# Sixteen-head attention: three PSUM banks for the scores and three for the shared ring, instead of two and four

## The chip, the cores and the metric

One NeuronCore of a Trainium2 chip runs the whole program in one launch. The metric is the device time of an execution in microseconds (us); of several executions the median counts, and less is better. Engines are named as in the profile: PE (TensorE matmul), PEld (TensorE weight load), DVE (VectorE), ACT (ScalarE), POOL (GpSimd), SP (SyncE, which issues DMAs here).

## What is computed

Eight residual sublayers run one after the other on x of 4 x 512 x 256: four cross attentions and four feed-forward layers in turn. The change touches the third only, the attention with 16 heads of 64 (`L1_xattn`). The reference for it, shortened:

```python
x = x + _L1_xattn_ref(_layernorm(x, axis=-1), ctx_768, Wq, Wk, Wv, Wo, bo)
...
q = x @ Wq            # 256 -> 16 heads of 64
k = context @ Wk      # 192 -> 16 heads of 64
v = context @ Wv
...
sim = jnp.einsum('bhid,bhjd->bhij', q, k) * SCALE
attn = jax.nn.softmax(sim, axis=-1)
out = jnp.einsum('bhij,bhjd->bhid', attn, v)
...
return out @ Wo + bo
```

## The kernel before, in words

**Units and slots.** `wide_head_attention` (L449) cuts the attention into 256 units: 4 batches x 16 heads x 4 blocks of 128 queries, each against all 512 keys of its batch. A unit's chain goes through four engines: PE multiplies the scores (L671 and L672, a matmul with the high and one with the low part of K), DVE takes the row maximum (L803), ACT the exponential with the row sum (L742), DVE the reciprocal of the sum (L808), POOL scales the row by it (L591), PE turns the 128 x 512 probabilities in four pieces (L678), ACT copies the turned tile as its high part (L734), DVE subtracts to get the low part (L798), and PE multiplies both parts with V (L694).

**The order is written out by hand.** Each engine runs one loop over slots and works in that order alone. In slot i PE turns unit i-5, multiplies the scores of unit i, does half a pair's product with V (of unit i-10), and then the slot's extras. DVE's slot i is: a piece of the next batch's layer norm (`prepare`), in every fourth slot the sum of two partial outputs (L815), the maximum of unit i, the reciprocal of unit i-2, the taking of the extras of slot i-1, and the low part of turned unit i-5. ACT's slot i is: the merge of a head (every fourth), the keeping of the extras of slot i-1, the exponential of unit i-1, and the high part of turned unit i-5.

**Extras.** Eight units are a packet (two heads). In slots 1, 3 and 5 of a packet PE projects Q, K and V of the next one (L622, L622, L630; in the text Q, K and V, with the slot's number). Every 32 slots four output projections (L641, in the text O) fall into slots 12, 14, 16 and 18 of 32, the first time at slot 44. In slots 41 and 43 of the first three batches two turned tiles of normalised x follow the projection (L649, X). A batch has 64 slots. In slots 20 to 47 of each of the first three batches DVE also prepares the next batch (L833 to L854): this stretch is called the preparing stretch here.

**Banks.** PSUM has eight banks. Scores of unit u lie in bank u modulo S_SETS (2). Turned probabilities and extras share a ring of four banks, T_BANKS, in the order in which PE writes them: item number n lies in bank n modulo 4. Two banks hold the products with V. Two waits of PE follow from it, the first ahead of the scores (L668), the second ahead of a ring item (L608):

```python
                if u >= S_SETS:
                    pe.wait_ge(exped, u - S_SETS + 1)
...
                if at[item] >= NT:
                    pe.wait_ge(ring_free, at[item] - NT + 1)
```

So the scores of unit u wait until ACT has exponentiated unit u-2, and a ring item waits until DVE has read the item four places earlier. A turned unit leaves its bank with L798, Q with the two halves of L771, K with those of L779, V with L787, an output with L793, X with L784. A wait before the first matmul of a group holds everything that PE has behind it.

Of the kernel before, what the change touches and what calls it, by code (L numbers as in the profile page):

```python
# [448 lines left out]
def wide_head_attention(nc, k, wq, wk, wv, wo, bo, results):  # L449
# [5 lines left out]
    P_UNITS = 2 * BT  # L455
    UNITS, PACKETS = BATCH * heads * BT, BATCH * CHUNKS
    GROUP = 4
    S_SETS, T_BANKS, O_BANKS = 2, [2, 3, 4, 5], [6, 7]
    NT = len(T_BANKS)
    PROBS, PAIR, LAG = 5, 2, 5  # L460
    MIX_LAG = LAG + PAIR + 3
# [2360 lines left out]
def build(nc, a, out):  # L2822
    with ExitStack() as ctx:
# [67 lines left out]
        def L1_xattn(w):  # L2891
            wide_head_attention(nc, k, w["Wq"], w["Wk"], w["Wv"], w["Wo"], w["bo"], results_of())
# [52 lines left out]
```

## Time and profile before

| | us |
|---|---|
| median of 3 executions | 3255.44 (3250.62 to 3258.41) |
| the profiled execution's own time | 3252.41 |
| its span in the profile | 3251.0 |
| first score matmul of the stage, from the span's start | 569.8 |
| last score matmul of the stage | 1181.4 |
| last output product of the stage taken by DVE | 1198.4 |
| PE, DVE, ACT, POOL busy over the whole span | 83%, 72%, 57%, 40% |
| granted TensorE clock over the span | 0.907 |

The stage that the change touches is about a fifth of the span. The profile gives each instruction's start and length, what ended the idle time before it, and the granted clock in a stretch (1.00 is 2.4 GHz, 0.50 is 1.2 GHz). Matmuls overlap one another and their ends are modelled, so PE's pace is read from the starts: in the rows below, the distance from one start to the next is what PE needs or waits. DVE instructions overlap by up to 0.1 us in the same way when neither waits.

### The profile page before, as it was taken

The numbers are of one execution on the slowest core, as the hardware profiler recorded it, in microseconds if no ns is written. First come the engines' busy times: TensorE is split into PE (matmuls) and PEld (weight loads), VectorE is DVE, ScalarE is ACT, GpSimd is POOL, SyncE is SP. The second block draws the span as 40 slices with busy tenths as digits, with TensorE's granted clock in tenths as the row PEclk, the third lists the DMA queues.
The fourth block names the chain that finished last, engine by engine and source line by source line (L and its number), as shares of the span: only waits on it lengthen the run. The fifth ranks groups of instructions, "written<-read, shape, count | busy, mean of one in ns | idle before, by whom it ended". The sixth has DMA issues, their size and how long they took to land. (4 is left out here: it accounts for less than half of the span.)

```text
span 3251.0 us, 52485 instructions
## 1 busy us (share of the span) xinstructions
PE 2690.5 (83%) x17556; PEld 2295.1 (71%) x17564; DVE 2350.0 (72%) x4993; ACT 1863.2 (57%) x3896; POOL 1293.0 (40%) x1162
## 2 busy tenths in 40 slices
PE   7749995899999984899569999999437967999936
PEld 4439995677777763899558888888416955888823
DVE  5425664888888873566568888888685755999978
ACT  1116773777777750677347777777133425899923
POOL 0056884532323225688642222222105635444500
PEclk9959997999999995899789999999658988999968
DMA  4016663100000011666400000000014534333010
GB/s 129 26 53 224 223 222 113 44 24 14 17 14 14 14 33 49 210 219 223 142 26 15 15 15 15 15 19 11 26 51 142 129 63 92 65 79 72 8 42 23
DMA packets 174151, 238.10 MB, mean 73 GB/s; under 512 B 27248, under 2 KB 135016, under 8 KB 173952
## 3 DMA queue, kind: packets, MB, share of 16 engines
q1 hardware_dynamic: 149152, 198.23, 20.9%
q0 software_dynamic: 12288, 25.31, 3.2%
q10 hardware_dynamic: 12512, 12.06, 1.1%
q8 instruction: 107, 1.75, 0.2%
q14 instruction: 92, 0.75, 0.1%
HBM read 172.68 MB, written 45.56 MB: 67 GB/s over the span
## 5 line engine op out<-in xcount | busy, mean ns | idle before, releaser
L591 POOL TENSOR_SCALAR probs<-probs,inv 128x512 f32<-128x512 f32 x256 | 178.5, 697 | 407.6 <-DVE inv L808 407.2
L2486 ACT ACTIVATE banks<-banks,bias 128x256 f32<-128x256 f32 (+1 forms) x432 | 191.8, 477 | 253.9 <-PE banks L2408 253.9
L2561 DVE CAST a_hi<-banks 128x512 fp32r<-128x512 f32 x248 | 171.0, 689 | 227.8 <-ACT banks L2486 226.7
L1050 POOL TENSOR_SCALAR probs<-probs,inv 128x1088 f32<-128x1088 f32 x128 | 150.1, 1173 | 460.0 <-DVE inv L1344 460.0
L1528 POOL TENSOR_SCALAR probs<-probs,inv 128x512 f32<-128x512 f32 x256 | 177.5, 694 | 200.9 <-DVE inv L1752 200.9
L803 DVE TENSOR_REDUCE neg_max<-banks 128x1 f32<-128x512 f32 x256 | 175.2, 684 | 83.2 <-PE banks L672 82.0
L1323 DVE TENSOR_TENSOR probsT_lo<-banks,probsT_hi 128x512 fp32r<-128x512 f32 (+1 forms) x320 | 201.3, 633 | 16.1 <-ACT probsT_hi L1243 8.8
L742 ACT ACTIVATE probs<-banks,neg_max 128x512 f32<-128x512 f32 x256 | 176.2, 688 | 46.2 <-DVE neg_max L803 44.4
L1664 ACT ACTIVATE probs<-banks,neg_max 128x512 f32<-128x512 f32 x256 | 178.1, 696 | 18.6 <-DVE neg_max L1747 18.2
L1747 DVE TENSOR_REDUCE neg_max<-banks 128x1 f32<-128x512 f32 x256 | 173.4, 678 | 19.8 <-PE banks L1588 16.5
L1243 ACT ACTIVATE probsT_hi<-banks 128x512 fp32r<-128x512 f32 (+1 forms) x320 | 169.4, 554 | 17.5 <-PE banks L1170 13.6
L2563 DVE TENSOR_TENSOR a_lo<-banks,a_hi 128x512 fp32r<-128x512 f32 x248 | 171.5, 691 | 8.5
L1170 PE MATMUL banks<-ident,probs 128*128 128x128 f32 x1152 | 168.2, 273 | 10.5 <-POOL probs L1050 10.5
L798 DVE TENSOR_TENSOR probsT_lo<-banks,probsT_hi 128x512 fp32r<-128x512 f32 x256 | 173.6, 679 | 2.6 <-ACT probsT_hi L734 0.5
L1742 DVE TENSOR_TENSOR probsT_lo<-banks,probsT_hi 128x512 fp32r<-128x512 f32 x256 | 171.0, 668 | 0.7 <-ACT probsT_hi L1656 0.7
L1170 PEld LDWEIGHTS banks<-ident,probs 128*128 128x128 f32 x1152 | 137.5, 141 | 47.8 <-issue 15.6
L1656 ACT ACTIVATE probsT_hi<-banks 128x512 fp32r<-128x512 f32 x256 | 154.3, 603 | 28.5 <-PE banks L1595 28.5
L734 ACT ACTIVATE probsT_hi<-banks 128x512 fp32r<-128x512 f32 x256 | 151.5, 593 | 24.0 <-PE banks L678 23.9
L2351 POOL TENSOR_TENSOR w_lo<-xT,w_hi 128x1024 fp32r<-128x1024 f32 x52 | 124.9, 2404 | 87.9 <-ACT w_hi L2450 87.9
L1327 DVE TENSOR_REDUCE main_max<-banks 128x1 f32<-128x1024 f32 x128 | 155.4, 1214 | 4.2 <-PE banks L1159 4.1
L1595 PE MATMUL banks<-ident,probs 128*128 128x128 f32 x1024 | 154.5, 273 | 0.4 <-DVEq L1705 0.4
L678 PE MATMUL banks<-ident,probs 128*128 128x128 f32 x1024 | 153.9, 272 | 0.6 <-DVE q_both L771 0.5
(433 smaller groups left out, 9732.1 us busy)
## 6 DMA issues: line engine op xcount, KB each, us to landing
first_raw<-in_L_ffn_W SPq DMA_DIRECT2D x32, 1024.0 KB, 7.1
xT<-in_L_ffn_W SPq DMA_DIRECT2D x30, 1024.0 KB, 6.1
first_raw<-in_L_ffn_fc_w SPq DMA_DIRECT2D x24, 1024.0 KB, 7.1
xT<-in_L_ffn_fc_w SPq DMA_DIRECT2D x22, 1024.0 KB, 6.2
rows<-sorted_x SPq DMA_DIRECT2D x46, 256.0 KB, 2.7
sorted_y<-y ACTq DMA_DIRECT2D x46, 256.0 KB, 3.2
k_hi<-k_hi SPq DMA_DIRECT2D x64, 128.0 KB, 2.4
k_hi<-k_hi SPq DMA_DIRECT2D x32, 256.0 KB, 3.5
```

The lines of the kernel that those rows point to most:

```text
L591: pool.tensor_scalar(probs[:, u % PROBS, :], probs[:, u % PROBS, :], inv[:, u % 8:u % 8 + 1], 1.0, ALU.mult, ALU.mult).then_inc(normed, 1)
L742: act.activation(probs[:, u % PROBS, :], k.ps[:, u % S_SETS, :], ACT.Exp, bias=neg_max[:, u % 8:u % 8 + 1], accum_out=den[:, u % 8:u % 8 + ...
L798: dve.tensor_tensor(pT_lo[to], k.ps[:, bank_of(("turn", u)), :].rearrange("p (t q) -> p t q", q=P), pT_hi[to].bitcast(F32), ALU.subtract). ...
L803: dve.tensor_reduce(neg_max[:, u % 8:u % 8 + 1], k.ps[:, u % S_SETS, :], AX.X, ALU.max, negate=True).then_inc(maxed, 1)
L1170: mm = pe.transpose(k.ps[:, bank_of(item), cols], probs[:, v % PROBS, t * P:(t + 1) * P], k.ident[:])
L1323: dve.tensor_tensor(pT_lo[to], src, pT_hi[to].bitcast(F32), ALU.subtract).then_inc(ring_free, 1)
L1528: pool.tensor_scalar(probs[:, u % PROBS, :], probs[:, u % PROBS, :], inv[:, u % 8:u % 8 + 1], 1.0, ALU.mult, ALU.mult).then_inc(normed, 1)
L1664: act.activation(probs[:, u % PROBS, :], k.ps[:, u % S_SETS, :], ACT.Exp, bias=neg_max[:, u % 8:u % 8 + 1], accum_out=den[:, u % 8:u % 8 + ...
L1742: dve.tensor_tensor(pT_lo[to], k.ps[:, bank_of(("turn", u)), :].rearrange("p (t q) -> p t q", q=P), pT_hi[to].bitcast(F32), ALU.subtract). ...
L1747: dve.tensor_reduce(neg_max[:, u % 8:u % 8 + 1], k.ps[:, u % S_SETS, :], AX.X, ALU.max, negate=True).then_inc(maxed, 1)
L2486: op = act.activation(up_of, up_of, act_fn, bias=bias[:, u, f:f + 1])
L2563: dve.tensor_tensor(a_lo[g % RING][:, :EACH * B], up_of, a_hi[g % RING][:, :EACH * B].bitcast(F32), ALU.subtract).then_inc(split_done, 1)
```

## The change

The scores get three banks (0, 1, 2), and the ring three (3, 4, 5):

```diff
     GROUP = 4
-    S_SETS, T_BANKS, O_BANKS = 2, [2, 3, 4, 5], [6, 7]
+    S_SETS, T_BANKS, O_BANKS = 3, [3, 4, 5], [6, 7]
     NT = len(T_BANKS)
```

`NT` becomes 3. Every instruction of every engine stays, in the same order on its engine; bank numbers and the values of PE's two waits change. The scores of unit u now wait for the exponential of unit u-3, and a ring item for the reading of the item three places earlier. In the order as built a single row of PE gains a wait, at the stage's very beginning, where the fourth ring item was free to start. The names: xT and wq are normalised x turned and the weights of Q, k_hi and k_lo the parts of K.

```order
 L671 MATMUL banks<-k_hi,q_both 128x512
 L672 MATMUL banks<-k_lo,q_both 128x512
-L622 MATMUL banks<-xT,wq 128x512 x2
-L671 MATMUL banks<-k_hi,q_both 128x512 [waits exped_9]
+L622 MATMUL banks<-xT,wq 128x512 [waits ring_free_9]
+L622 MATMUL banks<-xT,wq 128x512
+L671 MATMUL banks<-k_hi,q_both 128x512
 L672 MATMUL banks<-k_lo,q_both 128x512
 L671 MATMUL banks<-k_hi,q_both 128x512 [waits exped_9]
```

Nothing moved: the second packet's Q now waits for the ring, and the scores of unit 2 no longer wait. Everywhere else the same rows wait on the same semaphores, for other values.

## Rows read from the trace of the kernel before

**Rows 1.** Windows: length, busy PE, PEld, DVE, ACT, POOL; clock, DMA share, GB/s.

```profile
697.70:741.00 43.30, 41.92 (x271) 34.83 (x270) 37.88 (x78) 34.82 (x79) 13.89 (x21) 1.00 0.08 19
773.60:826.00 52.40, 46.91 (x290) 37.28 (x289) 50.96 (x119) 38.56 (x85) 15.63 (x22) 1.00 0.07 16
```

**Rows 2.** Waits, 589 to 1182 us: total us, times, longest.

```profile
PE banks L671 <- ACT probs L742: 24.6, 61, 0.8
```

**Rows 3.** Timeline, PE, a packet without outputs: start, length, in brackets idle before.

```profile
725.31 1.88 PE L622 MATMUL banks<-xT,wq 128*128 128x512 f32 x4
727.03 0.60 PE L678 MATMUL banks<-ident,probs 128*128 128x128 f32 x4
...
728.41 0.60 PE L678 MATMUL banks<-ident,probs 128*128 128x128 f32 x4
729.28 0.50 PE L671 MATMUL banks<-k_hi,q_both 128*128 128x512 f32 x1 [0.28 <-ACT probs L742]
...
730.32 1.88 PE L622 MATMUL banks<-ctxT,wk 96*128 96x512 f32 x4
...
735.33 1.95 PE L630 MATMUL banks<-wv,ctxT 96*128 96x128 f32 x16
```

**Rows 4.** Timeline, DVE, the same packet: a maximum, the taking of Q and of K.

```profile
728.13 0.69 DVE L803 TENSOR_REDUCE neg_max<-banks 128x1 f32<-128x512 f32 x1 [0.72 <-PE banks L672]
...
729.05 1.39 DVE L771 TENSOR_TENSOR q_both<-banks,q_both 64x512 fp32r<-64x512 f32 x2
...
733.82 1.37 DVE L779 TENSOR_TENSOR k_lo<-banks,k_hi 64x512 fp32r<-64x512 f32 x2
```

**Rows 5.** Timeline, PE and DVE, the stretch with outputs, slots 13 and 19 of 32.

```profile
751.17 1.37 DVE L779 TENSOR_TENSOR k_lo<-banks,k_hi 64x512 fp32r<-64x512 f32 x2
...
752.49 0.60 PE L678 MATMUL banks<-ident,probs 128*128 128x128 f32 x4
...
768.36 1.39 DVE L771 TENSOR_TENSOR q_both<-banks,q_both 64x512 fp32r<-64x512 f32 x2
...
769.44 0.60 PE L678 MATMUL banks<-ident,probs 128*128 128x128 f32 x4
```

**Rows 6.** Timeline, PE, a preparing stretch: K27, then Q41, turn, K43, O44, turn.

```profile
789.19 1.88 PE L622 MATMUL banks<-ctxT,wk 96*128 96x512 f32 x4
...
823.53 1.88 PE L622 MATMUL banks<-xT,wq 128*128 128x512 f32 x4
...
827.06 0.60 PE L678 MATMUL banks<-ident,probs 128*128 128x128 f32 x4
...
829.15 1.98 PE L622 MATMUL banks<-ctxT,wk 96*128 96x512 f32 x4 [0.46 <-DVE q_both L771]
...
832.79 1.89 PE L641 MATMUL banks<-wo,oT 128*128 128x256 f32 x8
834.71 0.63 PE L678 MATMUL banks<-ident,probs 128*128 128x128 f32 x4
```

**Rows 7.** Timeline, DVE, the same stretch.

```profile
789.07 1.39 DVE L771 TENSOR_TENSOR q_both<-banks,q_both 64x512 fp32r<-64x512 f32 x2
...
793.09 0.67 DVE L803 TENSOR_REDUCE neg_max<-banks 128x1 f32<-128x512 f32 x1
...
819.44 0.66 DVE L787 TENSOR_TENSOR v_both<-banks,v_both 128x512 fp32r<-128x512 f32 x1
...
826.79 0.69 DVE L803 TENSOR_REDUCE neg_max<-banks 128x1 f32<-128x512 f32 x1 [1.16 <-PE banks L672]
...
827.70 1.39 DVE L771 TENSOR_TENSOR q_both<-banks,q_both 64x512 fp32r<-64x512 f32 x2
...
833.19 1.37 DVE L779 TENSOR_TENSOR k_lo<-banks,k_hi 64x512 fp32r<-64x512 f32 x2
```

**Rows 8.** Windows, the stage's beginning: columns as in Rows 1.

```profile
570.00:575.00 5.00, 5.00 (x21) 4.67 (x22) 0.69 (x1) 0.58 (x1) 0.00 (x0) 0.53 0.01 3
```

## The prediction

> **What bounds the kernel now.** I read the windows of the stage first, then its waits, then the timeline of PE and DVE in the kinds of packet that occur. Windows: in a plain stretch (the first row) PE is busy 41.9 of 43.3 us and DVE 37.9; in a preparing stretch it is the other way round, DVE 51.0 of 52.4 and PE 46.9 [rows 1]. So PE sets the pace in most of the stage, DVE in the preparing stretches. The third number from the end is the granted clock, 1.00 in both, and the DMA share behind it is below a tenth: neither bounds anything here. Waits: PE stands 24.6 us, 61 times, ahead of scores for an exponential [rows 2]. That is the stall which a third score bank removes, and nothing else in this stage is as long on PE.
>
> The timeline tells why PE waits there. After Q or K, ACT must first keep that projection (two copies) and only then does the exponential of the unit before, so the scores of the next slot but one come late: the scores at 729.28 have 0.28 us of idle in brackets [rows 3]. By the starts the loss is larger, since modelled ends hide a part: from one turn to the next, with scores and half a product between, PE needs 1.38 where nothing waits (727.03 to 728.41), and K stands where that next turn would, 1.91 after its turn (728.41 to 730.32) [rows 3]. So 0.53 is lost.
>
> **What the third score bank gives.** The exponential that the scores then wait for is a slot older and long done. Behind them on PE's queue come half a product with V and then K, which so could start at 729.79 instead of 730.32 [rows 3].
>
> **What the ring of three takes: the plain packet.** K's item follows Q by three places (Q, two turns, K). With four banks it waits for the turned unit ahead of Q, read long ago; with three it waits for Q itself. DVE takes Q in two halves from 729.05, 1.39 us long, to 730.44 [rows 4]. The price of the handover: a projection that waited for the same pair of instructions started at 829.15, 0.06 after their end (827.70 + 1.39 = 829.09) [rows 6, 7]. A turn that follows on such a take started at 834.71, 0.15 after 834.56 (833.19 + 1.37) [rows 6, 7]. So K starts at 730.50, against 730.32: the 0.5 won ahead of the scores is lost again ahead of K, with 0.18 on top. DVE cannot take Q earlier: the take follows the maximum of the slot, that follows the slot's scores, and those follow Q and a turn on PE, with no score bank in this chain. V waits in the same way for K: 733.82 + 1.37 + 0.06 = 735.25, against 735.33 now [rows 3, 4], so 0.08 is won back. Of the 31 K after the first, 15 lie so, and 15 of the V: 15 x 0.18 - 15 x 0.08 = 2.7 - 1.2 = **+1.5 us**.
>
> **Packets among the outputs.** Here every slot has a turn and an extra, and a turn waits for the extra of two slots before. The turn of slot 13 waits for K11, taken at 751.17 + 1.37 = 752.54; with 0.15 it starts at 752.69 instead of 752.49 [rows 5], +0.20, in four places: +0.8. The turn of slot 19 waits for Q17, taken at 768.36 + 1.39 = 769.75; it starts at 769.90 instead of 769.44 [rows 5], +0.46. Slots 51 are alike: seven places, +3.2. Together **+4.0 us**. There is no exponential wait in these slots to win, as PE is filled by the extras.
>
> **The preparing stretch.** DVE is full, so earlier scores win nothing: they would only lie longer. DVE is late, and PE now waits for its takes. K27 can't start before Q25 is taken: 789.07 + 1.39 + 0.06 = 790.52, against 789.19, 1.33 late [rows 6, 7]. What is queued behind it on PE: a turn and the scores of slot 28, whose maximum DVE begins at 793.09 [rows 7]. From a projection's start to the next maximum that waits for nothing but its scores are 2.82 (725.31 to 728.13 [rows 3, 4]), which gives 793.34, so DVE stands 0.25. K35 is late in the same way, but there, by the same count, the maximum of slot 36 is ready in time. So DVE carries +0.25 from slot 28 on.
>
> At the stretch's end DVE runs out of work: it idles 1.16 before the maximum of slot 42 [rows 7]. V37 is taken at 819.44 + 0.66; plus 0.25 and 0.15, the turn of slot 40 starts at 820.50, and two slots of 1.38 later Q41 at 823.26, against 823.53 [rows 6]: 0.27 earlier, all that the third score bank wins there. The maximum moves to 826.52 and Q41's take ends at 828.82 (2.30 after the maximum's start, as 826.79 to 829.09 [rows 7]). But the turn of slot 43 now waits for this take, as X lies between: 828.97, against 827.06 [rows 6], +1.91. K43 comes 1.38 later, 830.35 (+1.20; its old wait of 0.46 goes under). O44 is the third item after K43 and waits for its take, which ended 5.41 us after K43's start (833.19 + 1.37 - 829.15 [rows 6, 7]): 835.82, against 832.79, +3.03. The turn of slot 45 had itself waited some 0.2 for that take (1.92 after O44, where the plain projection is followed after 1.72 [rows 3, 6]) and no longer does, so +2.8 stays. From there PE sets the pace and nothing gives it back. Three stretches: **+8.4 us**.
>
> **Sum.** 1.5 + 4.0 + 8.4 = +13.9. The profiled execution took 3252.4, so 3266.3; the median of the runs shown is 3.0 above it, so 3269.3 by the median. I put the forecast between them, at **3268**. Nothing outside the stage changes; what follows shifts.
>
> **Bounds of what no row shows.** No row has PE stand for DVE's takes while DVE is full. From below: DVE takes no harm (0 instead of 0.25, three times) and a turn's handover costs 0.06 instead of 0.15 (14 turns): 2 us less; and if the 1.91 ahead of slot 43's turn is made up to half, 3 less again: +9. From above: the delays of K27 and K35 reach DVE in full, 2 x 1.33 instead of 0.25 in each of three stretches, 7.2 more: +21. I take the value near the low end, since it is the one worked out from the rows of this very stretch. The forecast's own range is so 3263 (3255.4 + 9, rounded down) to 3276.
>
> **Rivals.**
>
> *Faster: the exponential was the only thing that held PE.* The waits of rows 2 go, the ring has room, and the time is 24.6 lower: 3228 by the profiled execution, 3231 by the median. It decides from the point where Q's take ends before PE gets to K, at 729.79; the row puts its end at 730.44 [rows 4], 0.65 too late, in every plain packet. For it speaks that this stall recurs in the same place of each packet. The Trainium skill (Perfetto Trace Analysis, section Optimization Strategy) says that a gap which repeats on the engine that ought to be full can mean too few buffers in SBUF or PSUM for the next tile; by it the third bank gives the 24.6. The trace agrees that the gap is one of PSUM; but its eight banks are all in use, and the bank comes from the ring. Chance 0.08.
>
> *No change that shows.* Only the small terms hold: the preparing stretch ends as now, because DVE gets to Q41 sooner than I count, by 1.9 us. Then 1.5 + 4.0 = 5.5: 3258 to 3261, within 0.2% (6.5 us, about what a measurement of this kernel can tell from no change). Against it: DVE has no idle time from slot 21 to 41 in which it could get ahead. Chance 0.14.
>
> *Much slower: PE's clock.* PE would stand some 2 us at K27, K35, the turn of slot 43 and O44, twelve times in all. At the stage's beginning a stretch of 5 us ran at a granted 0.53, that is at the lower level for most of it, though PE was busy throughout [rows 8]; before it PE had stood. If the clock fell after each of the twelve waits for some 2.5 us, PE would lose about 2.5 each: +30 on top, 3298. Against it: in the preparing stretches PE stands 5.5 of 52 us in pieces, at 1.00 [rows 1]. With the upper bound passed for another reason too, chance 0.06.
>
> That the change does nothing is excluded: the waits' values follow from the two numbers.
>
> **How the numbers follow.** The forecast's case, slower by 9 to 21, has 0.72; much slower 0.06; no change that shows 0.14; faster 0.08. Slower by over 0.2% is 0.78. The range of 8 in 10 takes the forecast's own range, most of the even case below it and a little above: 3256 to 3279.
>
> **What would show it.** In the profile after: PE's waits at L671 for ACT nearly gone; in their place waits of K (L622) for DVE's L771 in nearly every packet, about 2.3 us long at K27 and K35 and 0.6 to 0.7 in plain packets; turns (L678) of slots 19, 51 and 43 waiting for L771, and O44 (L641) about 1.9 us for L779; the first scores to the last longer by some 14 us than the 611.6 of now; the clock 1.00. It is wrong if K starts within a tenth of PE's own pace, if DVE idles in the preparing stretch by more than 1 us, or if the stage is shorter.

## The result, and the profile after

The kernel with three score banks and a ring of three takes 3279.59 us (median of 6 runs, 3273.42 to 3280.31), the kernel before 3255.99 (6 runs, 3250.62 to 3258.41): a ratio of 1.0070, 95% interval 1.0060 to 1.0081. It is slower by 23.6 us by the medians. The sign and the exchange of waits were as forecast; the size was not: 3268 was forecast, 12.6 above the median that the forecast started from, and the range ended at 3279 (the ratio puts the time at 3278.2 on the forecast's base of 3255.44).

The profiled execution took 3277.61 us (span 3276.2), 25.2 more than the one of before. Of that, 18.4 lie between the first scores and the last output taken: 629.0 us before (569.78 to 1198.78), 647.4 now (572.63 to 1220.00). In what follows these are the stage's two ends. The remaining 6.8 lie ahead of the stage (2.9) and behind it (4.0), where not an instruction differs. They are taken as scatter: in the profiles of all twelve kernels shown here the part behind the stage takes 2052.2 to 2057.9 us, whatever the stage's order, and the profiled execution of before had been 3.6 under its median.

The waits of the changed kernel, 589 to 1207 us, engine and line, what was waited for, total us, times, longest:

```profile
DVE neg_max L803 <- PE banks L672: 93.4, 100, 3.8
...
PE banks L622 <- DVE q_both L771: 21.0, 20, 2.3
...
PE banks L678 <- DVE q_both L771: 8.1, 10, 2.0
PE banks L630 <- DVE k_lo L779: 7.1, 23, 0.5
...
PE banks L641 <- DVE k_lo L779: 5.3, 3, 1.8
```

The row of PE at L671 for the exponential [rows 2] is not in the list any more: all 24.6 us are gone. In its place PE stands 21.0 us ahead of K for the taking of Q, 8.1 ahead of turns for the same, 7.1 ahead of V and 5.3 ahead of three outputs for the taking of K. Those are 41.5 us for 24.6, a difference of 17. That this lies near the stage's 18.4 is partly chance: in a preparing stretch DVE takes up some of PE's wait, and what the clock costs stands in no wait (with the ring of three alone, below, such waits grow by 12.5 in all, from 24.6 to 37.1, and the stage by 25.5). DVE, which had waited 72 us for scores, now waits 93.

**A plain packet** of the changed kernel, timeline of PE (start, length, in brackets the idle time before):

```profile
728.62 1.88 PE L622 MATMUL banks<-xT,wq 128*128 128x512 f32 x4
...
732.07 0.48 PE L671 MATMUL banks<-k_hi,q_both 128*128 128x512 f32 x1
...
733.80 1.98 PE L622 MATMUL banks<-ctxT,wk 96*128 96x512 f32 x4 [0.55 <-DVE q_both L771]
...
738.84 2.05 PE L630 MATMUL banks<-wv,ctxT 96*128 96x128 f32 x16 [0.29 <-DVE k_lo L779]
...
741.08 0.48 PE L671 MATMUL banks<-k_hi,q_both 128*128 128x512 f32 x1
```

and of DVE:

```profile
732.36 1.39 DVE L771 TENSOR_TENSOR q_both<-banks,q_both 64x512 fp32r<-64x512 f32 x2
...
737.41 1.37 DVE L779 TENSOR_TENSOR k_lo<-banks,k_hi 64x512 fp32r<-64x512 f32 x2
```

The scores at 732.07 wait for nothing (the row with the 0.28 of before [rows 3]). But the take of Q ends at 732.36 + 1.39 = 733.75, and K starts 0.05 later. From Q to K are now 5.18 us (728.62 to 733.80) instead of 5.01, from K to V 5.04 instead of 5.01 [rows 3]. The weight load of K tells one thing more, first before, then now:

```profile
730.20 0.31 PEld L622 LDWEIGHTS banks<-ctxT,wk 96*128 96x128 f32 x2
```

```profile
733.80 0.30 PEld L622 LDWEIGHTS banks<-ctxT,wk 96*128 96x128 f32 x2 [0.75 <-DVE q_both L771]
```

Before, it began 0.12 ahead of K's first matmul (730.32 [rows 3]), beside the matmuls ahead of it. Now it is held by the same wait and begins together with that matmul. K's group is 1.98 long instead of 1.88 [rows 3], V's 2.05 instead of 1.95.

**A preparing stretch** (the one of rows 6 and 7), PE of the changed kernel:

```profile
795.07 3.22 PE L622 MATMUL banks<-ctxT,wk 96*128 96x512 f32 x4 [2.16 <-DVE q_both L771]
...
835.36 0.63 PE L678 MATMUL banks<-ident,probs 128*128 128x128 f32 x4 [2.02 <-DVE q_both L771]
...
836.85 3.48 PE L622 MATMUL banks<-ctxT,wk 96*128 96x512 f32 x4
...
843.90 1.97 PE L641 MATMUL banks<-wo,oT 128*128 128x256 f32 x8 [1.76 <-DVE k_lo L779]
```

and DVE, its first row the maximum of slot 28:

```profile
799.67 0.69 DVE L803 TENSOR_REDUCE neg_max<-banks 128x1 f32<-128x512 f32 x1 [1.94 <-PE banks L672]
...
833.83 1.39 DVE L771 TENSOR_TENSOR q_both<-banks,q_both 64x512 fp32r<-64x512 f32 x2
...
841.70 0.69 DVE L803 TENSOR_REDUCE neg_max<-banks 128x1 f32<-128x512 f32 x1 [3.79 <-PE banks L672]
...
842.38 1.37 DVE L779 TENSOR_TENSOR k_lo<-banks,k_hi 64x512 fp32r<-64x512 f32 x2
```

The three waits stand where the forecast put them: 2.16 ahead of K27, 2.02 ahead of the turn of slot 43, 1.76 ahead of O44. What it did not put there is the length of two K: 3.22 and 3.48 instead of 1.88. The windows tell why (length, busy PE, PEld, DVE, ACT, POOL; clock, DMA share, GB/s):

```profile
790.00:795.00 5.00, 2.79 (x19) 2.24 (x17) 4.86 (x9) 4.32 (x10) 1.57 (x2) 1.00 0.02 3
795.00:800.00 5.00, 4.93 (x15) 2.96 (x16) 3.03 (x8) 1.64 (x3) 0.69 (x1) 0.66 0.00 0
800.00:805.00 5.00, 4.71 (x37) 4.34 (x36) 4.96 (x12) 3.70 (x10) 1.39 (x2) 1.00 0.23 52
836.00:841.00 5.00, 5.00 (x19) 2.81 (x18) 1.92 (x4) 1.23 (x3) 0.69 (x1) 0.66 0.00 0
841.00:846.00 5.00, 3.24 (x19) 2.72 (x18) 3.42 (x6) 2.49 (x6) 0.69 (x1) 1.00 0.24 56
```

Right behind the waits the granted clock is 0.66 for 5 us, so the lower of the two levels for some two thirds of them, and 1.00 again after. Each such fall takes 5 x 0.34 = 1.7 us of PE's work. Behind its first 5 us, most of which run at the lower level in both kernels ([rows 8] for the one before), the stage read in windows of 4 us has three (at 795, 836 and 1000); the kernel before has none. Where PE has no slack, the time goes into the stage. In the first preparing stretch, where nothing falls, the same maximum of slot 28 waits only 0.27:

```profile
635.50 0.69 DVE L803 TENSOR_REDUCE neg_max<-banks 128x1 f32<-128x512 f32 x1 [0.27 <-PE banks L672]
```

**Where it adds up.** Starts of score matmuls, the difference counted from the first (569.78 and 572.63):

| slot | before | after | difference grown to |
|---|---|---|---|
| 20 (batch 1 starts to be prepared) | 615.45 | 614.95 | -3.35 |
| 46 | 680.82 | 683.39 | -0.28 |
| 84 (batch 2) | 772.90 | 777.44 | +1.69 |
| 110 | 838.25 | 849.22 | +8.12 |
| 148 (batch 3) | 930.30 | 943.26 | +10.11 |
| 174 | 995.64 | 1013.34 | +14.85 |
| 244 | 1162.88 | 1184.06 | +18.33 |

So the first twenty slots win 3.35; the three preparing stretches cost 3.07, 6.43 and 4.74, together 14.2; everything else costs 7.4 (1.97 + 1.99 + 3.48). Behind slot 244 it stays: +18.4 at the last output taken.

### The profile page after: what moved, and what is told of

It reads as the page before. It is cut to its first block and busy times, and to the rows that moved or that the text cites. A ratio compares the mean times of both kernels' runs of the same rounds, so it can differ in the third digit from the quotient of the medians.

```text
span 3276.2 us, 52493 instructions
## 1 busy us (share of the span) xinstructions
PE 2693.5 (82%) x17564; PEld 2297.8 (70%) x17564; DVE 2351.5 (72%) x4993; ACT 1862.4 (57%) x3896; POOL 1293.0 (39%) x1162
## 5 line engine op out<-in xcount | busy, mean ns | idle before, releaser
L1664 ACT ACTIVATE probs<-banks,neg_max 128x512 f32<-128x512 f32 x256 | 178.2, 696 | 18.8 <-DVE neg_max L1747 18.4
L1170 PE MATMUL banks<-ident,probs 128*128 128x128 f32 x1152 | 168.2, 273 | 10.5 <-POOL probs L1050 10.5
L1170 PEld LDWEIGHTS banks<-ident,probs 128*128 128x128 f32 x1152 | 137.4, 141 | 47.8 <-issue 15.6
L678 PE MATMUL banks<-ident,probs 128*128 128x128 f32 x1024 | 155.1, 274 | 12.0 <-DVE q_both L771 8.1
L678 PEld LDWEIGHTS banks<-ident,probs 128*128 128x128 f32 x1024 | 120.2, 141 | 51.0 <-issue 36.3
```

What stands on the lines that cost most here:

```text
L678: mm = pe.transpose(k.ps[:, bank, t * P:(t + 1) * P], probs[:, u % PROBS, t * P:(t + 1) * P], k.ident[:])
L1170: mm = pe.transpose(k.ps[:, bank_of(item), cols], probs[:, v % PROBS, t * P:(t + 1) * P], k.ident[:])
L1664: act.activation(probs[:, u % PROBS, :], k.ps[:, u % S_SETS, :], ACT.Exp, bias=neg_max[:, u % 8:u % 8 + 1], accum_out=den[:, u % 8:u % 8 + ...
```

## The experiments

The theory was: the exponential's wait is exchanged for waits of a ring of three; what decides is whether an item has left its bank when the third item after it comes, and DVE's take of Q or K (after the maximum, 1.4 us long) is too late for that. The falls of the clock behind the longest waits come on top. Rivals: the third score bank does harm by itself, as scores run ahead of DVE; a single neighbour in the order (X, or K so close behind Q) is to blame, and not the ring's length; and, for the remedy, the exponential's wait needs score banks and not another order on ACT.

### The ring of three alone

```diff
-    S_SETS, T_BANKS, O_BANKS = 2, [2, 3, 4, 5], [6, 7]
+    S_SETS, T_BANKS, O_BANKS = 2, [3, 4, 5], [6, 7]
```

> The ring of three alone, scores with two banks as before (bank 2 left unused). My theory: K and V start when DVE has taken Q and K, whether the scores have two banks or three, so this loses what the change loses and the 3 to 5 us besides that a third score bank wins at the stage's start and end and in the preparing stretches: 22 to 32 us slower than the kernel before, 0 to 8 slower than the change. Rival: the third bank is worth the 24.6 us of exponential waits and the ring costs some 45; then this is 40 to 50 us slower than the kernel before.

3281.33 us against 3254.42, ratio 1.0081 (1.0064 to 1.0098); the stage 25.5 us longer than before. Its waits:

```profile
PE banks L671 <- ACT probs L742: 14.8, 53, 0.5
...
PE banks L622 <- DVE q_both L771: 8.9, 6, 1.8
...
PE banks L678 <- DVE q_both L771: 8.1, 10, 2.0
...
PE banks L641 <- DVE k_lo L779: 5.3, 3, 1.8
```

The time is in the range expected, 26.9 us over the kernel before. The ring alone does the whole harm, and the third score bank gives back little: 7 us of stage by this profile of the change and 4 by the one further below, of which 3.8 lie in the first twenty slots (here +0.48 at slot 20, with three score banks -3.35). The waits of turns and outputs have the same figures as in the change to a tenth.

### The change with x turned later

The two turned tiles of x (X) leave the slots 41 and 43, where one of them lies between Q41 and the turn of slot 43; they come in slots 54 and 56.

```diff
-    STATS_AT, AGGR_AT, NORM_AT, TURN_X_AT, BIAS_AT = 8, 12, 16, 21, 27
+    STATS_AT, AGGR_AT, NORM_AT, TURN_X_AT, BIAS_AT = 8, 12, 16, 34, 27
```

> The change with the two tiles of normalised x turned in slots 54 and 56 instead of 41 and 43 (three batches). My theory: with X between Q41 and K43 the ring makes the turn of slot 43 wait for Q41 and O44 for K43, some 2.8 us in each of three stretches, and the waits of about 2 us there also let the clock fall at K43; X at 54 and 56 costs back 0.5 to 1 each. 5 to 11 us faster than the change, so 12 to 19 slower than the kernel before. Rival: DVE's load of the preparing stretch sets its end wherever X stands; then within 2 us of the change.

3272.09 us, ratio 1.0055 (1.0034 to 1.0076): some 5 us under the change by the ratios (0.0015 of 3256), at the low edge of what was expected, and the intervals overlap, so the total alone proves little. The stage tells more: it is +15.1, and from slot 20 to 46 the difference to before now grows by -1.0, +1.5 and +1.6 instead of 3.07, 6.43 and 4.74. O44's wait for K43 has gone from the list of waits. So X between Q41 and the turn did set the end of the preparing stretch. The clock still falls four times, now behind the waits of K27 and K35 (2.16 to 2.33) in the second and third stretch; no fall comes at K43. The X cost elsewhere what they no longer cost there: from slot 46 to slot 84 the difference grows by 5.0 instead of 2.0, and three projections now wait for the reading of X, up to 1.1 us.

### The same change once more

> The change once more, for its clock: the stage is 15 to 20 us longer than before in the profile, and one to five of the K projections behind a wait of PE run at about half their pace (3.2 us instead of 1.7), not the same ones in every execution. Rival: none slow, or always the same three; then the slow K are no matter of chance. Time as measured for the change, 18 to 27 us slower than the kernel before.

3280.27 us, ratio 1.0073 (1.0057 to 1.0090); stage +21.7, above the 15 to 20 expected. The kernel is the same to the letter, so this shows what differs between executions. From slot 20 to 46 it loses 5.5, 5.5 and 6.4. K27 and its surroundings at the place of the row with 3.22 above:

```profile
794.75 2.08 PE L622 MATMUL banks<-ctxT,wk 96*128 96x512 f32 x4 [2.16 <-DVE q_both L771]
796.62 1.06 PE L678 MATMUL banks<-ident,probs 128*128 128x128 f32 x4
...
837.22 1.88 PE L622 MATMUL banks<-ctxT,wk 96*128 96x512 f32 x4
```

and two windows:

```profile
790.00:794.00 4.00, 2.48 (x16) 1.92 (x15) 3.86 (x8) 3.64 (x9) 1.40 (x2) 1.00 0.02 4
794.00:798.00 4.00, 3.25 (x10) 2.10 (x11) 3.37 (x7) 1.50 (x3) 0.86 (x2) 0.81 0.00 0
```

The wait is the same 2.16; the projection is near its full speed this time (2.08, against 1.98 behind a shorter wait), and the turn behind it slow (1.06 instead of 0.60), as the fall begins a little later. At K43, which took 3.48 in the first profile, nothing falls. This execution has falls at 650, 796, 817, 960 and 1001: five places to three, and 10 us of PE's work to 5, as the first lasted twice as long. Each begins near the end of a wait of 2.0 to 2.3 us (from 0.4 before it to 1.8 behind it), of which each profile has nine (K27, K35 and the turn of slot 43, three times); none begins behind the three waits of 1.8 at O44. Not all of it reaches the stage: two falls at K27 and K35 of one stretch, 3.4 us of PE's work, go with 5.5, which is 2.4 over the 3.07 of the stretch without a fall. The waits are the kernel's, the falls behind them come in some executions and not in others.

### Q, K and V spread out

With three score banks; Q, K and V in slots 1, 4 and 7 of a packet, an output in slot 0 of each packet, X in slots 46 and 48, and two more tiles of outputs' input, which the later outputs need. Of the edit, the lines for Q, K, V and the outputs:

```diff
-        if i >= 0 and r in (1, 3, 5) and n + 1 < PACKETS:
-            found.append(("qkv"[r // 2], n + 1))
+        if i >= 0 and r in (1, 4, 7) and n + 1 < PACKETS:
+            found.append(("qkv"[r // 3], n + 1))
...
-        if n >= 0 and r in range(0, 2 * BT, 2) and n < PACKETS // GROUP:
-            found.append(("out", BT * n + r // 2))
+        if n >= 0 and r in range(0, BT * P_UNITS, P_UNITS) and n < PACKETS // GROUP:
+            found.append(("out", BT * n + r // P_UNITS))
```

> The change's banks (three and three), but Q, K and V in slots 1, 4 and 7 of a packet instead of 1, 3 and 5, one output in slot 0 of each packet instead of four in slots 12 to 18 of 32, X in slots 46 and 48, and eight instead of six sets for the merged heads. My theory: with three slots between Q and K the third item back is a turn, so neither K nor V nor a turn waits for a take in plain stretches, and the third score bank keeps the exponential waits away: 10 to 20 us faster than the kernel before; preparing stretches stay bound by DVE. Rival: three ring banks are too few wherever the extras stand; then 10 or more slower than the kernel before.

3269.85 us, ratio 1.0039 (1.0025 to 1.0053): a miss, slower than before where faster was expected; stage +13.5. Its waits say what I had overlooked:

```profile
PE banks L678 <- DVE q_both L771: 21.3, 30, 2.0
PE banks L678 <- DVE k_lo L779: 11.2, 27, 0.8
```

With more turns between the projections, the third item after Q is not K but the turn of slot 4. It would come 4.5 us after Q's start, and in the plain packets the take ends 5.1 to 5.2 after it, with the extras at their old places and at these. So with DVE's take behind the maximum, a ring of three is too short for a projection as such, not for a certain neighbour. As outputs and X moved in the same kernel, its +13.5 can't be put down to one of the moves.

### The change with takes ahead of the maximum

```diff
+                for item in extras(i - 1) if i else ():
+                    take(item)
                 if i < UNITS:
                     maximum(i)
                 if 0 <= i - 2 < UNITS:
                     invert(i - 2)
-                for item in extras(i - 1) if i else ():
-                    take(item)
```

> The change (three and three banks), but DVE takes the extras of the slot before ahead of the slot's maximum instead of behind it. My theory: the ring waits are as long as a projection stays in its bank, so a take that no longer follows scores and maximum ends about 1.1 us earlier for Q and 0.9 for K; the third item back is then free within 0.2 us of PE's own pace in plain packets, and the waits of slots 13 and 19 go; three score banks bear the later maximum. 20 to 36 us faster than the change, so between 12 faster and 4 slower than the kernel before. Rival: DVE's own load sets the pace and its order changes nothing: within 5 us of the change.

3255.23 us against 3255.68, ratio 1.0001 (0.9991 to 1.0010): all that the change had cost is won back by DVE's order alone, with the banks of the change. Q, K and the take of Q in a plain packet, PE and DVE:

```profile
723.84 1.88 PE L622 MATMUL banks<-xT,wq 128*128 128x512 f32 x4
...
728.43 1.98 PE L622 MATMUL banks<-ctxT,wk 96*128 96x512 f32 x4
```

```profile
726.99 1.39 DVE L771 TENSOR_TENSOR q_both<-banks,q_both 64x512 fp32r<-64x512 f32 x2 [0.63 <-ACT q_both L719]
```

The take ends 4.54 after Q's start instead of 5.13 (733.75 - 728.62), 0.6 earlier and not 1.1, as DVE now waits for ACT's keeping; K follows 0.05 later, 4.59 after Q instead of 5.18. That is within 0.1 of PE's own 4.5. The waits that remain:

```profile
PE banks L622 <- DVE q_both L771: 7.8, 6, 1.4
...
PE banks L641 <- DVE k_lo L779: 3.0, 3, 1.0
PE banks L678 <- DVE q_both L771: 2.9, 3, 1.0
```

The stage is 2.8 us shorter than before's. Some 0.7 of that is the stage's beginning, where the clock was low for less long (0.66 granted over the first 5 us instead of 0.51); behind it the clock does not fall. So neither the third score bank nor a shorter ring does harm that shows once the take comes earlier. Whether DVE's order would also win with the banks of before and ACT's order as it was, no run tells.

### The exponential first, with the banks of before

If the wait of rows 2 comes from ACT's order, it can be cured there, with no bank moved. First the exponential ahead of the merge and of the keeping:

```diff
+                if 1 <= i <= UNITS:
+                    exp(i - 1)
                 j = i - MIX_LAG - 1
                 if 0 <= j < UNITS and (j + 1) % BT == 0:
                     merge(j // BT)
                 for item in extras(i - 1):
                     keep(item)
-                if 1 <= i <= UNITS:
-                    exp(i - 1)
```

> The kernel before (two score banks, ring of four), but ACT does the exponential of a slot ahead of the merge and of the keeping of the extras. My theory: the exponential waits come from ACT's order and not from too few score banks; in plain stretches they all go (some 28 of 0.52 us) and the ring of four adds none, in the preparing stretches DVE is full and nothing is won: 10 to 16 us faster than the kernel before. Rival: the scores lack a bank, whatever ACT's order; then within 3 us of the kernel before.

3264.86 us, ratio 1.0029 (1.0019 to 1.0039): a miss. The slots behind a projection fell from 1.90 to 1.38 as meant, but the merge is now late, DVE's sum of the two partial outputs waits for it, and behind that sum stands the maximum:

```profile
DVE oT L815 <- ACT oT L751: 35.5, 55, 0.8
```

In the kernel before that wait occurs once, for 1.2 us, at the stage's end. The wait had moved into the slots of the merge. Then only the keeping behind the exponential:

```diff
-                for item in extras(i - 1):
-                    keep(item)
                 if 1 <= i <= UNITS:
                     exp(i - 1)
+                for item in extras(i - 1):
+                    keep(item)
```

> The kernel before (two and four banks), ACT's order merge, exponential, keeping of the extras, turned tile: the merge stays first, where the try before had it behind the exponential. My theory: that try removed the exponential waits of 0.5 behind Q and K as meant, and paid with 1.4 in slots 7 and 8 because DVE stood for the late merge; with the merge first again this is 5 to 14 us faster than the kernel before. Rival: any time won behind Q and K comes back as a wait later in the packet, as DVE's work of a packet is too close to PE's; then within 3 us of the kernel before.

3244.50 us against 3255.68, ratio 0.9963 (0.9951 to 0.9976), some 11 us faster than before: the version that beats both. The stage is 11.8 us shorter (some 0.7 of it, again, from a beginning at 0.66), and what is left of the wait is

```profile
PE banks L671 <- ACT probs L742: 15.8, 36, 0.8
```

### Both orders, with two and with three score banks

Three more kernels combine the two orders: ACT's of the last one (merge, exponential, keep) with the change's banks; the same with DVE's takes ahead of the maximum; and both orders with the banks of before. The edits are those shown.

> The change's banks (three and three) with ACT's order merge, exponential, keep. My theory: with three score banks the exponential's place on ACT no longer matters, and PE waits for DVE's takes of Q and K through the ring of three; those follow the maximum on DVE, not ACT's order. So this stays beside the change: ratio 1.004 to 1.010, waits of PE (L622, L678) for L771 as many as in the change, the first scores to the last output taken 645 to 655 us. Rival (the early exponential is worth its 11 us whatever the banks): ratio 1.001 to 1.004, stage about 636.

3280.57 us, ratio 1.0071 (1.0054 to 1.0088), stage +22.4, and its waits are those of the change:

```profile
PE banks L622 <- DVE q_both L771: 21.2, 20, 2.3
...
PE banks L678 <- DVE q_both L771: 8.1, 10, 2.0
```

With the ring of three and the take behind the maximum, ACT's order is worth nothing, as expected.

> As e_three_exp, and DVE takes the extras ahead of the maximum. My theory: the take then waits for ACT's keep, which now comes after the exponential, some 0.9 us later than in e_take_first, so part of what e_take_first won back is lost again: ratio 1.000 to 1.005, 0 to 15 us above e_take_first. Rival (the two orders add up, third bank without its ring's cost): ratio below 0.997, under 3246 us.

3288.16 us, ratio 1.0095 (1.0078 to 1.0112): the direction was expected, the size was not, by the ratios some 31 us above the kernel with the takes first, where 0 to 15 were; stage +32.7.

> The banks of before (two and four) with both orders: ACT merge, exponential, keep, and DVE takes ahead of the maximum. My theory: with a ring of four the take is not what PE waits for, so taking it first gains nothing and can delay the maximum: ratio 0.996 to 1.000, 0 to 12 us above e_merge_exp_keep. Rival (the take first helps by itself): ratio below 0.995.

3283.27 us, ratio 1.0085 (1.0068 to 1.0101): by the ratios some 40 us above the version with ACT's order alone, where 0 to 12 were expected; stage +23.9. Two rows of the waits of this last one:

```profile
PE banks L671 <- ACT probs L742: 45.2, 69, 1.7
...
DVE q_both L771 <- ACT q_both L719: 28.3, 24, 1.3
```

DVE now stands at the take until ACT has kept the projection, the keeping stands behind an exponential, and the maximum that the next exponential needs stands behind the take. The waits fit this loop, but they do not prove it: with the takes first and ACT's order as it was, DVE already stood 20.2 us at that place (24 times), and PE's 45.2 for the exponential are what is new against the version with ACT's order alone (15.8). With two score banks no run separates the takes from the pair of orders; with three, the pair is 31 us slower than the takes alone. By this reading the size was missed because I counted the delay of the take and not that of the maximum behind it. Each of the two orders helped with the other engine's order as it was, each with banks of its own (the takes with three and three, the exponential with two and four); together they do harm with either. In the stage of this last kernel the clock fell once behind its first 5 us, at the scores of slot 4, behind a wait of 1.59:

```profile
580.00:585.00 5.00, 3.58 (x13) 3.09 (x14) 3.07 (x7) 2.63 (x6) 1.37 (x2) 0.66 0.11 25
```

Behind its other waits, of up to 1.7, nothing falls.

## Why the prediction was off in size, point by point

- **The exponential's wait goes.** Right: no row of it is left.
- **The handover and the plain packet.** The step into K was right: 0.05 against 0.06 assumed, Q to K longer by 0.17 against 0.18. What was missed is the weight load behind a wait. From Q to the scores behind V the packet took 12.16 us before (725.31 to 737.47, start of L671) and takes 12.46 now (728.62 to 741.08), +0.30 where the sum had 0.18 - 0.08 = +0.10: the missing 0.2 are the two groups' lengths, 0.1 each, of K and V, with the weight load that begins late. I had priced the start of the waiting group and not its length, though the waiting K of rows 6, 1.98 long beside the plain 1.88, stood there.
- **Packets among the outputs.** Right: a turn behind K11 comes 0.22 later (0.20 forecast), slots 19 and 51 lose 0.48 (0.46 forecast). All that lies outside the first twenty slots and the preparing stretches costs 7.4, where the two terms together had 5.5. By the starts of the slots, twelve plain packets at 0.26 are 3.1 of it, where their term had 1.5 for fifteen, and the waits among the outputs 4.3, where theirs had 4.0; so the lengths of the waiting groups are most of the difference.
- **The preparing stretch.** Right in place, and in size wherever the clock holds: the first one lost 3.07, against 2.8. The waits of K27, slot 43's turn and O44 came as counted, and so did DVE's idle time ahead of the maximum of slot 28, 0.27 for 0.25. DVE idling over 1 us in the stretch had been named as a sign of being wrong. It does so in two ways: 1.94 at that maximum where the clock fell in K27, which the sum did not have, and 2.1 to 3.8 ahead of the maximum of slot 44, behind the late turn of slot 43 that the sum did have.
- **The clock: the step that failed.** "PE would stand some 2 us ... twelve times in all" was a rival of the forecast, with 0.06, and counted as all twelve or none. The row held against it was a stretch of 52 us at 1.00 in which PE stands 5.5 us in pieces [rows 1], and pieces are not one wait of 2 us. The price of the rival was off too: 2.5 us at the lower level are 1.25 us of PE's work and not 2.5. The runs show a part: three of twelve places in the first profile, five in the second, 1.7 us of PE's work each, and twice that in one. In the first profile the stretch without a fall lost 3.07, the one with two 6.43, the one with one 4.74: 1.7 for each fall, that is 3 x 1.7 = 5 us in all. (In the second profile less than the full 1.7 arrives for falls at K27 and K35.) So the term for the preparing stretches was 8.4 where 14.2 were measured, 9.2 from waits and 5 from the clock. What makes it fall at one place in one execution and not in the next is open: the same kernel and the same wait of 2.16 were followed by a K of 3.22 and by one of 2.08.
- **The stage's beginning: not counted at all.** In the first twenty slots the third score bank does win, 3.35 us. The first rows of the stage in rows 8 were read for their clock only. The ring alone, which has no third score bank, is at +0.48 there.
- **What the sum is against.** The terms gave +13.9; the stage grew by 18.4 in the one profile and 21.7 in the other, the medians by 23.6 (interval 19.5 to 26.4). Between the terms and the first profile lie -3.35 from the beginning, +1.9 from the plain packets and outputs, +5 from the clock, and +0.8 from waits in the preparing stretches: 18.3. The remaining 2 to 5 us between stage and medians are not settled: the falls vary from execution to execution, and so does the rest of the program. (A slip besides: the low end of the forecast's own range, 3255.4 + 9, is 3264 and not 3263.)
- **The rivals.** That the 24.6 are all won failed where the forecast had it fail: at the take of Q, behind which K starts. The Trainium skill (Perfetto Trace Analysis, section Optimization Strategy) names too few buffers as one possible reason of a gap that repeats, and asks which instruction the waiting engine waits for and how that could start sooner. The runs bear out the second half: the bank from the ring made it 0.7% slower, and the exponential two copies earlier in ACT's order, with the banks as they were, 0.37% faster. What a bank more in all would give, no run shows, as all eight are in use.

## What to carry to other kernels

A ring's length is right when an item's stay (from the start of its writing to the end of its reading, here 5.1 us) is shorter than the time in which the next n items come (4.5 us for three places; a stay of 4.54 cost the stage nothing); check that before a bank is taken from a ring, item by item, turns and projections alike. When an engine waits for another engine's result, look first at what stands ahead of that result in the other engine's order: here two copies moved behind an exponential were worth more than a bank, though the same move was worth nothing with the ring of three, and went with harm where DVE's take stood ahead of the maximum. And a wait ahead of a matmul group is to be priced with the weight load that it holds up, and with the falls of the clock that came behind the longest waits here.

## What was not expected of the hardware

- Behind single waits of PE of 2.0 to 2.3 us, in a stage that behind its beginning otherwise ran at a granted 1.00, the clock fell in 3 of 9 such places in one execution and in 5 in another of the same kernel, in part at different ones: 0.66 over 5 us, and 1.00 again after. Each fall took 1.7 us of PE's work, one of them 3.4. In another kernel one came behind a wait of 1.59.
- A projection that starts behind a semaphore wait takes 0.1 us longer (1.98 against 1.88, V 2.05 against 1.95). Its first weight load starts together with its matmuls there (733.80 and 733.80), and 0.12 ahead of them, beside earlier ones, where nothing waits (730.20 and 730.32).
